# A graph kernel on one core: narrow one-input compares for the pair one-hots, and an add moved ahead of them

## The edit

The pair one-hots of a group were two compares with two tensor inputs, each 128x1280. They become 20 compares of 128x128 with one tensor input and one value per partition, sources and targets in turn, and the two index tables become fp32. The add of the first pair moves from behind the parts to the head of the iteration.

```diff
-        pair_src = carve(CSTEPS // 2).bitcast(bf16)
-        pair_dst = carve(CSTEPS // 2).bitcast(bf16)
+        pair_src = carve(CSTEPS)
+        pair_dst = carve(CSTEPS)
...
                 g = group_no(o, k)
                 reached(dve, S("pairs_summed"), g - 1)
-                for a, index in enumerate((pair_src, pair_dst)):
-                    i = V.tensor_tensor(
-                        pair_hot(k, a).rearrange("p (s c) -> p s c", s=CSTEP),
-                        iota_bf[:, 0:P].unsqueeze(1).to_broadcast([P, CSTEP, P]),
-                        index[:, ds(g * CSTEP, CSTEP)].unsqueeze(2).to_broadcast([P, CSTEP, P]), ALU.is_equal)
+                for s in range(CSTEP):
+                    for a, index in enumerate((pair_src, pair_dst)):
+                        i = V.tensor_scalar(pair_hot(k, a)[:, s * P:(s + 1) * P], iota_bf[:, 0:P],
+                                            index[:, ds(g * CSTEP + s, 1)], None, ALU.is_equal)
                 i.then_inc(S("pair_hots"), 1)
...
             def l2(o, k):
+                add_first_pair(o, k)
                 if live(o, k, 0):
                     hots("l2", group_no(o, k), k)
                     pair_hots_of(o, k)
                 if live(o, k, 3):
                     rest_of("l2", k, 3, rows_in_slot(k - 3), 0, group_no(o, k) - 3)
                 if live(o, k, 4):
                     third_part("l2", k, 4, rows_in_slot(k - 4), 0, group_no(o, k) - 4)
-                add_first_pair(o, k)
                 add_sums("l2", o, k, F)
```

## What the kernel has to compute

```python
def L2(feat, weight, src, dst, etypes):
    h_rel = jnp.einsum('nf,rfo->rno', feat, weight)      # 16 relations
    return jax.ops.segment_sum(h_rel[etypes, src], dst, num_segments=3125)

x = layernorm(x + L0(x, edge_index, edge_attr_8, ...))
x = layernorm(x + L1(edge_index, edge_type_9, x, ...))
x = layernorm(x + L2(x, L2_gnn_weight, src, dst, edge_type_16))
x = layernorm(x + L3(x, edge_index, ...))   # 3 attention convolutions over src, dst
```

## Where the time went without the edit

| What | Value |
|---|---|
| median of 3 runs | 3231.15 us (3222.06 to 3242.61) |
| the profiled execution's own time | 3234.4 us |
| its span in the trace | 3232.7 us |
| VectorE busy over the span | 2141.5 us (66%) |
| TensorE matmuls busy | 1780.1 us (55%) |
| ScalarE busy | 1093.3 us (34%) |
| GpSimd busy | 1021.6 us (32%) |
| pair one-hots (L1345), 220 instructions | 318.5 us busy, 276.4 us idle before them |

### Profiler output for the unedited kernel

How to read it: one execution, slowest core, us unless ns; L and a number is a source line. 1 busy time by engine, 2 the same in 40 slices (tenths; PEclk the granted TensorE clock), 3 DMA queues, 4 the chain that set the end, 5 groups by cost and what they waited for, 6 DMA issues and landing times.

```text
span 3232.7 us, 39691 instructions
## 1 busy us (share of the span) xinstructions
PE 1780.1 (55%) x11105; PEld 1097.4 (34%) x11160; DVE 2141.5 (66%) x3697; ACT 1093.3 (34%) x1850; POOL 1021.6 (32%) x952
## 2 busy tenths in 40 slices
PE   2015667666687963044444444344667466665666
PEld 1003445444465432033333333342333223322222
DVE  5476555455566555077777776326888888888888
ACT  2001111111122022033333332333656566656666
POOL 4702666566621207677777730000000000000000
PEclk8555555555556575555565656765777777787788
DMA  3100111111100041021222212783332333333331
GB/s 105 26 0 9 24 25 24 23 24 24 24 16 2 0 164 44 22 82 62 82 64 79 71 63 88 270 293 110 122 121 105 132 122 122 112 132 122 122 124 59
DMA packets 106220, 259.74 MB, mean 80 GB/s; under 512 B 45142, under 2 KB 61207, under 8 KB 103199
## 3 DMA queue, kind: packets, MB, share of 16 engines
q1 hardware_dynamic: 77855, 228.41, 19.7%
q0 software_dynamic: 28160, 28.89, 3.9%
HBM read 179.30 MB, written 77.90 MB: 80 GB/s over the span
## 4 chain that ended last, share of the span: by engine, by line
PE 33%; DVE 31%; issue 14%; another core or an unknown queue 11%; ACT 4%; DMA 3%; DVEq 3%; SPq 1%; POOL 0%; ACTq 0%
PE PS L1893 8%; DVE arena L1431 7%; DVE arena L1453 6%; DVE arena L1345 4%; DVE arena L1463 4%; PE PS L1787 3%; PE PS L1746 3%; PE PS L1783 3%; PE PS L1681 3%; PE PS L1678 3%; DMA arena<-pair_counts 2%; PE PS L1649 2%; DVE arena L1109 2%; DVE arena L1110 2%
## 5 line engine op out<-in xcount | busy, mean ns | idle before, releaser
L1345 DVE TENSOR_TENSOR arena<-iota_bf,arena 128x1280 bf16<-128x1280 bf16 x220 | 318.5, 1490 | 276.4 <-PE PS L1787 146.9
L1893 PE MATMUL PS<-arena,node_h 128*65 128x320 f32 x1000 | 391.7, 537 | 194.1 <-DVE arena L1463 193.2
L884 ACT ACTIVATE arena<-arena,node_cols 128x640 f32<-128x640 f32 x375 | 309.3, 825 | 259.2 <-DVE arena L1453 258.6
L1453 DVE SCALAR_TENSOR_TENSOR arena<-arena,node_cols 128x640 f32<-128x640 f32 x375 | 330.1, 882 | 96.6 <-PE PS L1893 83.1
L641 POOL DMA_INDIRECT rows_ring<-src_rows,idx_ring x260 | 277.3, 1067 | 300.0 <-DVE nB L1255 135.9
L641 POOL DMA_INDIRECT rows_ring<-rel_rows,idx_ring x260 | 297.6, 1145 | 190.4 <-issue 96.2
L1783 PE MATMUL PS<-zero_pairs,ident_bf 128*128 128x256 bf16 (+1 forms) x276 | 108.3, 513 | 437.2 <-issue 313.6
L1463 DVE TENSOR_TENSOR arena<-arena 128x640 f32<-128x640 f32 x375 | 306.8, 821 | 0.0
L1893 PEld LDWEIGHTS PS<-arena,node_h 128*65 128x65 f32 x1000 | 151.7, 168 | 414.5 <-DVE arena L1463 304.6
L887 ACT ACTIVATE arena<-arena 128x640 f32<-128x640 f32 x375 | 276.3, 737 | 11.9
L773 ACT ACTIVATE hot_T<-PS 128x512 bf16<-128x512 bf16 x110 | 65.7, 597 | 597.3 <-remote 326.2
(11 more groups left out here) (294 smaller groups left out, 3174.5 us busy)
## 6 DMA issues: line engine op xcount, KB each, us to landing
arena<-pair_counts SPq DMA_DIRECT2D x100, 800.0 KB, 4.3
arena<-edge_mask SPq DMA_DIRECT2D x75, 800.0 KB, 6.1
pair_counts<-arena SPq DMA_DIRECT2D x22, 1600.0 KB
edge_mask<-arena SPq DMA_DIRECT2D x25, 800.0 KB, 5.0
rel_rows<-arena SPq DMA_DIRECT2D x25, 512.0 KB, 2.6
arena<-attr_parts SPq DMA_DIRECT2D x440, 6.0 KB
rows_ring<-src_rows,idx_ring POOLq DMA_INDIRECT x260
rows_ring<-rel_rows,idx_ring POOLq DMA_INDIRECT x260
```

The source lines that it names most:

```text
L884: A.activation(w_slot(t), w_slot(t), ACT.Relu, bias=node_col(n, 3)[:, b:b + 1])\
L1345: i = V.tensor_tensor(pair_hot(k, a).rearrange("p (s c) -> p s c", s=CSTEP), iota_bf[:, 0:P].unsqueeze(1).to_broadcast([P, CSTEP, P]), ind ...
L1453: V.scalar_tensor_tensor(out=w_slot(t), in0=rows[:, CHUNK * P:], scalar=node_col(n, 2)[:, b:b + 1], in1=rows[:, 0:CHUNK * P], op0=ALU.min, ...
L1893: i = T.matmul(bank(c % 2 * 2 + half, 0, 320, F + 1), node_hs[n % 2][:, b * (F + 2):b * (F + 2) + F + 1], w_slot(t)[:, half * 320:(half + ...
```

## Timing with the edit

Slower: a run takes 1.9% more time than it did.

The change made the kernel slower: 3303.9 us against 3243.7 us (medians of 10 runs each), a ratio of 1.0188 with a 95% interval of 1.0155 to 1.0222. The forecast was 3117 us. Times of one kernel differ between sessions (the kernel before took 3243.7 us here and 3217.9 us beside the experiments), so every ratio compares kernels of one session.

What follows compares the result with a forecast made beforehand. VectorE's 4.6 to 5.2 us a group was taken to bound the second gather pass, with GpSimd next. At 5.1 us a group, some 99 steady groups save 1.15 us each, 114 us, for 3117 us (range 3060 to 3195).

Steps and rivals of the forecast that it cites:

- the add of the first pair holds TensorE back: Second gather pass: TensorE's pair sums wait for VectorE's add, last in an iteration, leaving VectorE idle 1.66 us every group.
- 114 us: Second gather pass: forecast saving of the whole change, some 99 steady groups at 1.15 us each.
- the 5.1 us that were forecast: Second gather pass: likeliest time of a group after the change, with VectorE needing 4.6 to 5.2 us.
- The forecast's 6.25 us for a group: Second gather pass before the change: 32 gathers, four to a group, in 50 us.
- TensorE's 2.3 us of clearing and summing pairs: Second gather pass: with the add moved ahead, these run beside 3 us of compares and the 1.66 us should vanish.
- GpSimd, busy 4 us and more a group: Second gather pass: next after VectorE, some 16 groups ahead, holding the pass to 5 to 5.8 us a group at worst.
- 20 narrow compares take 2.8 to 3.4 us: One-hots of a group: 128-column compares at a pitch of 0.14 to 0.17 us; no gain, perhaps 0.5 us lost.
- The way to slower that was named: Narrow compares at 0.28 us or more without overlap: 5.6 us for 20, kernel near 3335 us; slower by over 1%: 0.06.

## Afterwards

### Why the prediction was wrong

The main cause of the slower kernel is the narrow compares: with them alone, and the add left where it was, the kernel took 3284.6 us against 3217.9 us, a ratio of 1.0196, as much as the whole change (1.0188). Twenty compares of 128 columns take 3.38 us where two of 1280 took 2.90 us, and in the order of before those 0.48 us are in every turn of the loop that sets a group's time: for 110 groups an estimate of 53 us of the 67 us lost; the rest is not placed. What was to pay for them many times over, the earlier add, gave almost nothing: alone it took the kernel from 3217.9 to 3200.5 us, a ratio of 0.9946.

- **That the add of the first pair holds TensorE back and costs VectorE 1.66 us a group: right about the wait, too large for what can be won.** In kernels with three of four gathers of a group left out, the moved add took a group from 6.40 to 5.24 us, 1.16 us of the 1.66 us, and the kernel from 3119.2 to 2997.2 us. The move together with the narrow compares took a group from 6.40 to 5.70 us and the kernel to 3048.0 us there, 71 us where the forecast for that pair of changes was 114 us. Single groups of the changed kernel do take the 5.1 us that were forecast. The forecast's 6.25 us for a group of the kernel before, counted from gathers, was 6.42 us counted from ScalarE's copies.
- **That TensorE's 2.3 us of clearing and summing pairs would run beside the compares and the 1.66 us of waiting vanish: this is the step that failed.** It took for granted that the signal of TensorE's pair sums reaches the engines that wait within about 0.3 us, as it did in the kernel before. With the add moved and all gathers in place, that signal came late (over 0.6 us behind the start of the last pair matmul) in 56 of 69 groups of the changed kernel, up to 8.2 us, and in one group VectorE and ScalarE stood idle together for about 5 us. With a quarter of the gathers none was late, in either form of compare. The gathers cost a group nothing in the old order (6.42 and 6.40 us), 1.07 us in the new one with wide compares and 1.64 us with narrow ones, and the gain of the move was lost there. The same step left out a second thing: between its sums of gathered rows and the clear of the pair sums, TensorE's sequencer loads the group's ten slot numbers, 1.07 to 5.4 us and 2.1 us on average. In the old order most of that load is hidden in a wait. In the new one, with wide compares, a quarter of the gathers and no late pair signal, groups with a load over 3 us took 8.6 us and those with one under 1.5 us took 4.6 us.
- **The late signals could have been seen before the change.** TensorE's other signal, that of the sums of gathered rows, was late in 60 of 68 groups of the kernel before (median 1.3 us, up to 3.1 us), and in none of 70 with a quarter of the gathers. The engines that wait for it came to it later still, so it cost nothing. The prompt pair signal was the exception, and the change put its waiters where that no longer held.
- **That GpSimd, busy 4 us and more a group, would at worst hold the pass to 5 to 5.8 us: wrong in kind.** It was judged by its own rate alone. It did not set the pace, as it waits for ScalarE's indices in the changed kernel; taking three of four gathers away won 1.64 us a group there, and with them went the late signals.
- **That 20 narrow compares take 2.8 to 3.4 us: right, at its upper end.** One starts 0.165 us after the other (3.38 us for 20), and a loss of up to 0.5 us was allowed for. It was counted against a gain of 1.66 us that did not come. The Trainium skill, "Perfetto Trace Analysis", section "Optimizing Scalar/DVE Operations", gives a fixed cost of about 60 ns to a VectorE operation on SBUF and advises fewer and larger ones. An estimate from that page alone is 20 times 60 ns, 1.2 us of fixed cost a group. The trace agrees in direction: a wide compare spends 1.1 ns a column and a narrow one, at 0.165 us for 128 columns, 1.3 ns, though a one-input operation of 3200 columns took 993 ns in the kernel before, only 0.31 ns a column.
- **The way to slower that was named did not happen.** It had each narrow compare cost 0.28 us or more without overlap, for 7.3 us a group and 3335 us. They last 0.25 us, but overlap. That the changed kernel did take 7.34 us a group is a coincidence: 3.38 us of it are compares, and not 5.6 us.

The parts add up roughly: 1.96% for the compares less 0.54% for the move is 1.4%, and 1.9% was measured. With the narrow compares in place the move cost 0.31 us a group while gathers ran (7.34 against 7.03 us) and won 1.46 us a group behind the last gather (5.39 against 6.85 us); why it costs more beside narrow compares is not settled.

Whether TensorE's sums are late or only their signals is settled in part. The ends of matmuls in the profile are modelled, but their starts and the signals are recorded. In the changed kernel 34 pairs of successive signals rise within 0.13 to 0.21 us of each other, though the matmuls that raise them start at least 0.9 us apart, with other matmuls between them; the kernel before has no such pair, nor has any kernel with a quarter of the gathers. So in those pairs at least the earlier signal was held back after its sum was done. By which path gathers hold a signal back stays open: the runs took away GpSimd's instructions and the DMA traffic of the gathers together. The Trainium skill, "SBUF — State Buffer", section "SBUF: two separate sides", puts engines and DMAs on separate sides of SBUF and keeps TensorE clear of the port that VectorE and GpSimd share; the late signals do not contradict that, as no run here shows a matmul's own access to SBUF slowed.

### What to carry to other kernels

That one signal of an engine is prompt in the trace does not say that its signals are prompt: before a sum takes a wait away, look at the engine's other signals, those that nobody waits for too, beside GpSimd's gathers, and at what its sequencer loads between two batches. Splitting two wide two-input operations of VectorE into 20 narrow one-input ones gains nothing at 128 columns, as 20 starts at 0.165 us outweigh the faster columns. When a change has two parts, measure each alone: here the narrow compares alone cost 2% and the moved add alone won 0.5%, though it won 122 us (3119.2 to 2997.2 us) once three quarters of the gathers were gone.

### What the runs showed of the hardware

- TensorE's signals came late while GpSimd's gathers ran. The median delay from the last pair matmul's start to its semaphore was 0.33 us in the kernel before and 2.08 us in the changed one, with a largest of 8.16 us, and 0.33 us at most in all three kernels with a quarter of the gathers. For the signal of the row sums the median was 1.31 us in the kernel before and 0.26 us there with a quarter of the gathers.
- Signals held back rise close together: 0.13 to 0.21 us apart in 34 cases of the changed kernel, where the matmuls behind them start 0.9 us apart or more.
- The load of ten numbers from SBUF by TensorE's sequencer took 1.07 us at least, about 2.1 us on average and 5.4 us at most, with all gathers and with a quarter of them alike.
- The start of the pass holds a stall of about 100 us that the gathers make: with a quarter of them the kernel before reached ScalarE's copy of group 20 at 1319.7 us instead of 1435.6 us, while its groups stayed at 6.40 us and the kernel went from 3217 to 3119 us. With all gathers VectorE stands idle there for 62.0 and 28.4 us in two waits. It belongs to neither part of the change.
- GpSimd's gather instructions last longer beside wide two-input compares than beside narrow one-input ones, in either order. Between 1500 and 1800 us they took 1177 ns on average in the kernel before and 1110 ns with the add moved alone, against 981 ns in the changed kernel and 974 ns with the narrow compares alone.
